# Attention row maxima from the float16 high parts in 32-row tiles, as one burst per round, with seven query chunks of 192, 384 and five times 512

## The chip, the cores and the metric

The kernel runs as one program on all 8 cores of one Trainium2 chip, each core working on one of the 8 images of the batch. The time is device microseconds from start to end of the slowest core.

## The reference

The input is 8 images of 56 x 56 positions with 64 channels. Each image goes through a normalisation, a squared-similarity mixing over all positions, a conformer block (feed-forward, attention, convolution, feed-forward) and a mixture of 16 experts. The change is in the attention, over T = 3136 positions, with 4 heads of 16 channels:

```python
scores = jnp.einsum('bhqd,bhkd->bhqk', q, k) * hd ** (-0.5)
...
idx = jnp.arange(T)[:, None] - jnp.arange(T)[None, :] + (T - 1)
bias = rel_bias[idx].transpose(2, 0, 1)
attn = jax.nn.softmax(scores + bias[None], axis=-1)
o = jnp.einsum('bhqk,bhkd->bhqd', attn, v).transpose(0, 2, 1, 3).reshape(B, T, D)
return o @ out_w.T + out_b
```

The softmax needs, for each query and head, a number near the row's maximum that is subtracted ahead of the exponential. Any number close enough to the maximum gives the same result, since the division by the row's sum takes it out again.

## The kernel before

**Operands.** Queries and keys of a head, with the position bias written as 16 more features, are 32 rows. They are projected for all four heads at once, so that head h stands on rows 32h to 32h + 31, and are kept in float16 as a high part (Q4 and K4, which are the memory of Z2 and of G) and a low part. DMAs then spread them over QB and KB, where each head has 96 rows: high x high, high x low and low x high in one product. Two further rows of QB (96 and 97) hold the negated maximum of each query, which a score matmul thus subtracts by itself.

**Chunks and rounds.** The queries are cut into chunks (AWIDTHS, line 30): 192, 256, 320, 384, 448, 512, 512, 512. Within a chunk the kernel walks over the 25 key tiles of 128 keys; one step over a key tile is called a round here. A round has, on TensorE (PE), four score matmuls (line 935, one for each head, 128 keys x the chunk's width), each into one of three PSUM banks (seven in the last chunk); on ScalarE (ACT) four exponentials of them (line 972); and on PE the values of the round three before (line 906): four float32 matmuls, each with the 32 value columns of a head, on four column groups of the array, which add into bank 7. A float32 matmul is two passes, so one block of values shows eight records. Score n waits until the exponential of score n - 3 has freed its bank.

**Maximum pass.** The maxima of chunk m are made during chunk m - 1. The keys are cut into 7 groups of 448, the queries into tiles of 128. A maximum step (pe_max_step, line 673) is two matmuls, a pair of heads, of 128 queries x 448 keys into two banks, 3 and 4 or 5 and 6, in turn; VectorE (DVE) reduces both banks with one instruction (line 685) into pmx. A step may not start before DVE has read the step before last, from the same banks (semaphore max_read). Where a chunk's width is no multiple of 128, the last 64 queries of all four heads make one step (line 678). A 512-wide chunk takes 7 x 8 = 56 steps, a 384-wide one 42. The first 21 rounds of chunk i make the steps of chunk i + 1 that are still to be done, and its last four rounds (TURN_TILES) the first of chunk i + 2: ahead(m) is 4/25 of the steps of chunk m - 1. When all steps of a chunk are read, DVE takes the maximum over the key groups (dve_max_of_chunk, lines 693 to 699), PE turns it into rows (pe_max_rows, line 707) near the end of the chunk, and ACT copies these into QB (line 718).

**Order.** PE runs a list written out by hand, in order. ORDER (line 884) says what a round is: digits are scores of heads, a, b and c are thirds of the round's maximum steps, V is the block of values, v and w its two halves by columns. Below 448 columns a round is `0aV1b2c3`, from 448 on `0av1b2w3c`, and in the last chunk, which has no maximum pass beside it, `V0123`. steps_at shares the steps out as evenly as whole numbers allow. DVE copies the output of a finished chunk out of bank 7 (dve_copy, line 976) between two maximum steps; the first block of values of the next chunk waits for that (semaphore o_copied).

Of the kernel before, what the change touches and what calls it, by code (L numbers as in the profile page):

```python
# [17 lines left out]
T = SIDE * SIDE  # L18
# [6 lines left out]
KT = (T + 127) // 128  # L25
KDUP = 128 * KT - T
HEADS, HD = 4, 16
QC = 448
NQC = T // QC
AWIDTHS = [192, 256, 320, 384, 448, 512, 512, 512]  # L30
NAC = len(AWIDTHS)
AT0 = [sum(AWIDTHS[:i]) for i in range(NAC + 1)]
AW = max(AWIDTHS)
ATILE, HTILE = 128, 64
QT = AW // ATILE
assert AT0[NAC] == T and all(w % HTILE == 0 for w in AWIDTHS)
FK = 2
FB = 2 * FK
TAPS = 31
# [34 lines left out]
def build(nc, x, tables, trig, iota, sel, params, dw, w_conv, w_f1u, w_f1d, w_f2u, w_f2d,  # L74
          wqk, wv, wo, w_pw1, w_pw2, w_gate, b_gate, w_e1, w_e2, w_e3, out):
    with ExitStack() as ctx:
# [571 lines left out]
        def steps_of(m):  # L648
            return NQC * steps_per_kc(m)
# [7 lines left out]
        def pe_max_step(pe, m, p):  # L657
            g = steps_before(m) + p
            kc, n = divmod(p, steps_per_kc(m))
            keys, bank = slice(QC * kc, QC * (kc + 1)), 3 + 2 * (g % 2)  # L660

            pe.wait_ge(max_read[g % 2], g // 2 + 1)

            def operands(h, queries):
                if m:
                    return QB[0:MROW, h, queries], KB[0:MROW, h, keys]
                return QM[:, h, queries], K4[:, keys]

            if n < HEADS // 2 * full_tiles(m):
                t, pair = divmod(n, 2)  # L670
                for e in range(2):
                    q, k = operands(2 * pair + e, slice(AT0[m] + ATILE * t, AT0[m] + ATILE * (t + 1)))
                    mm = pe.matmul(ps[:, bank + e, 0:QC], q, k, start=True, stop=True)  # L673
            else:
                for h in range(HEADS):
                    half = slice(HTILE * (h % 2), HTILE * (h % 2 + 1))
                    q, k = operands(h, slice(AT0[m + 1] - HTILE, AT0[m + 1]))
                    mm = pe.matmul(ps[half, bank + h // 2, 0:QC], q, k, start=True, stop=True)
            mm.then_inc(max_ready, 1)
# [196 lines left out]
        with nc.Block() as block:  # L876
            NEXP = KT * HEADS
            LAG = 3
            LAST = NAC - 1
            LAST_SLOTS = 7  # L880
            TURN_TILES = 4


            ORDER = ["0aV1b2c3" if w < 448 else "0av1b2w3c" for w in AWIDTHS[:-1]] + ["V0123"]

            def turn(i):

                return KT - TURN_TILES

            def ahead(m):  # L890

                return steps_of(m - 1) * (KT - turn(m - 2)) // KT if 2 <= m < NAC else 0

            def pe_values(pe, i, k, part):
                whole = part == "V" or k in (0, KT - 1)
                if whole and part == "w":
                    return
                if part != "w":
                    if k == 0:

                        pe.wait_ge(o_copied, i + 1)
                    pe.wait_ge(exp_ready, i * NEXP + (EXP_SLOTS + HEADS * (k + 1)))
                w = AWIDTHS[i]
                half = slice(0, w) if whole else slice(0, w // 2) if part == "v" else slice(w // 2, w)
                for h in range(HEADS):
                    mm = pe.matmul(ps[32 * h:32 * h + 32, 7, half], V[:, k, 32 * h:32 * h + 32], PR[:, k % PV_SLOTS, h, half],  # L906
                                   start=(k == 0), stop=(k == KT - 1))
                if part != "v" or whole:
                    mm.then_inc(o_part, 1)


            ROWS_N = HEADS * (KT - 1)

            def score_bank(i, n):

                return n % LAST_SLOTS if i == LAST else (n + (n >= ROWS_N)) % EXP_SLOTS

            def pe_scores(pe, i, j, h):
                n = HEADS * j + h

                if n < EXP_SLOTS:
                    pe.wait_ge(exp_ready, i * NEXP + min(n + 2, EXP_SLOTS))
                elif i == LAST:
                    if n >= LAST_SLOTS:
                        pe.wait_ge(exp_ready, i * NEXP + (n + 1 + EXP_SLOTS - LAST_SLOTS))
                elif ROWS_N <= n < ROWS_N + EXP_SLOTS - 1:
                    pe.wait_ge(exp_ready, i * NEXP + (n + 2))
                elif n == ROWS_N + EXP_SLOTS - 1:

                    pe.wait_ge(mq_ready, i * HEADS + 2 * HEADS)  # L930
                else:
                    pe.wait_ge(exp_ready, i * NEXP + (n + 1))
                if j == 0:
                    pe.wait_ge(mq_ready, i * HEADS + (h + 1))
                pe.matmul(ps[:, score_bank(i, n), 0:AWIDTHS[i]], KB[0:MROW + 2, h, key0(j):key0(j) + 128],  # L935
                          QB[0:MROW + 2, h, chunk(i)], start=True, stop=True).then_inc(st_ready, 1)

            def steps_at(i, j, part):

                if j < turn(i):  # L940
                    m, first, end, k, of = i + 1, ahead(i + 1), steps_of(i + 1), 3 * j + part, 3 * turn(i)
                else:
                    m, first, end, k, of = i + 2, 0, ahead(i + 2), 3 * (j - turn(i)) + part, 3 * (KT - turn(i))
                return m, range(first + k * (end - first) // of, first + (k + 1) * (end - first) // of)

            def pe_chunk(pe, i):
                for j in range(KT):
                    for what in ORDER[i]:
                        if what in "0123":
                            pe_scores(pe, i, j, int(what))  # L950
                        elif what in "abc":
                            m, steps = steps_at(i, j, "abc".index(what))
                            for p in steps:
                                pe_max_step(pe, m, p)
                        elif j >= LAG:
                            pe_values(pe, i, j - LAG, what)
                        elif i:
                            pe_values(pe, i - 1, KT + j - LAG, what)
                    if i < LAST and j == KT - 2:
                        pe.wait_ge(exp_ready, i * NEXP + (ROWS_N + 1))  # L960
                        pe_max_rows(pe, i + 1, ROWS_N % EXP_SLOTS)

            def act_chunk(act, i):
                for j in range(KT):
                    if j == KT - 1 and i < LAST:
                        act_max_rows(act, i + 1, ROWS_N % EXP_SLOTS)

                    act.wait_ge(o_part, i * KT + (j + 1))
                    for h in range(HEADS):
                        n = HEADS * j + h  # L970
                        act.wait_ge(st_ready, i * NEXP + (n + 1))
                        act.activation(PR[:, j % PV_SLOTS, h, 0:AWIDTHS[i]], ps[:, score_bank(i, n), 0:AWIDTHS[i]], ACT.Exp).then_inc(exp_ready, 1)  # L972

            def dve_copy(dve, i):
                dve.wait_ge(o_part, i * KT + (KT + PV_SLOTS))
                dve.tensor_copy(OS[:, chunk(i)], ps[:, 7, 0:AWIDTHS[i]]).then_inc(o_copied, 1)  # L976

            @block.tensor
            def _(pe):

                pe.wait_ge(high_landed, 16 * 4 * HEADS)
                pe.wait_ge(low_landed, 16 * 2 * HEADS)
                for i in range(NAC):
                    pe_chunk(pe, i)
                for k in range(KT - LAG, KT):
                    pe_values(pe, LAST, k, "V")

            @block.scalar
            def _(act):
                act.preload_act_table_set(LN_EXP)  # L990
                for i in range(NAC):
                    act_chunk(act, i)

            @block.vector
            def _(dve):
                for m in range(1, NAC):
                    begin = ahead(m)

                    copy_at = begin + (3 * LAG - 2) * (steps_of(m) - begin) // (3 * turn(m - 1))
                    for p in range(begin, steps_of(m)):  # L1000
                        if p == copy_at and m > 1:
                            dve_copy(dve, m - 2)
                        dve_max_step(dve, m, p)
                    dve_max_of_chunk(dve, m)
                    if m < LAST:
                        for p in range(ahead(m + 1)):
                            dve_max_step(dve, m + 1, p)
                for i in range(LAST - 1, NAC):
                    dve_copy(dve, i)
# [576 lines left out]
```

## Time and profile before

| | us |
|---|---|
| median of 3 runs | 1166.01 |
| the 3 runs | 1083.13, 1200.63, 1166.01 |
| profiled execution: span of the slowest core (core 1) | 1082.3 |
| spans of all cores | 1076.7 to 1082.3 |
| PE busy | 1002.3 |
| DVE busy | 714.5 |
| ACT busy | 702.2 |
| attention, from the first score to the last exponential | 478.7 |

The profiled execution's time is its span, 1082.3 us, with less than 1 us around it: the lowest of the three runs is 1083.13 us. What the profile tells therefore belongs to executions like the lowest one, and not to those that the median stands for. A PE record's length is its latency: matmuls follow each other faster than that, so the distance from one start to the next tells what one costs.

### The profile page before, as it was taken

The numbers are of one execution on the slowest core, as the hardware profiler recorded it, in microseconds if no ns is written. First come the engines' busy times: TensorE is split into PE (matmuls) and PEld (weight loads), VectorE is DVE, ScalarE is ACT, GpSimd is POOL, SyncE is SP. The second block draws the span as 40 slices with busy tenths as digits, with TensorE's granted clock in tenths as the row PEclk, the third lists the DMA queues.
The fourth block names the chain that finished last, engine by engine and source line by source line (L and its number), as shares of the span: only waits on it lengthen the run. The fifth ranks groups of instructions, "written<-read, shape, count | busy, mean of one in ns | idle before, by whom it ended". The sixth has DMA issues, their size and how long they took to land. (4 is left out here: it accounts for less than half of the span.)

```text
span 1082.3 us, 15877 instructions; the slowest of 8 cores (1076.7 to 1082.3 us)
## 1 busy us (share of the span) xinstructions
PE 1002.3 (93%) x6120; PEld 389.6 (36%) x6120; DVE 714.5 (66%) x929; ACT 702.2 (65%) x1390; POOL 170.1 (16%) x127
## 2 busy tenths in 40 slices
PE   4979999899599999999999999999999498899998
PEld 3433333343343433333333333322245244333333
DVE  3676666426598888887887778730159727866665
ACT  3534555677377777777777787789873386555554
POOL 0677000004200000000000000000109101233332
PEclk9999999998899999999999999999999699999999
DMA  7000000000800000000000000000000000000000
GB/s 221 5 1 1 1 1 1 0 1 1 179 2 1 2 1 1 1 1 1 1 1 1 2 1 1 2 1 2 1 0 1 0 1 1 5 5 5 5 5 10
DMA packets 10507, 12.72 MB, mean 12 GB/s; under 512 B 7904, under 2 KB 8736, under 8 KB 10144
## 3 DMA queue, kind: packets, MB, share of 16 engines
q1 hardware_dynamic: 9760, 9.46, 3.5%
q0 software_dynamic: 384, 1.61, 0.7%
q8 instruction: 48, 0.79, 0.3%
q10 hardware_dynamic: 288, 0.66, 0.2%
q14 instruction: 27, 0.22, 0.1%
HBM read 6.09 MB, written 0.80 MB: 6 GB/s over the span
## 5 line engine op out<-in xcount | busy, mean ns | idle before, releaser
L972 ACT ACTIVATE PR<-ps 128x512 f32<-128x512 f32 (+5 forms) x800 | 359.9, 508 | 105.8 <-PE ps L935 95.3
L685 DVE TENSOR_REDUCE pmx<-ps 128x2 f32<-128x896 f32 x343 | 361.2, 1088 | 86.1 <-PE ps L673 78.6
L935 PE MATMUL ps<-QB,KB 98*128 98x512 f16 (+5 forms) x800 | 224.4, 336 | 16.2 <-DMA KB<-G 8.7
L906 PE MATMUL ps<-PR,V 128*32 128x256 f32 (+6 forms) x2152 | 188.6, 423 | 0.4 <-DVE XHL L976 0.4
L673 PE MATMUL ps<-KB,QB 96*128 96x448 f16 x616 | 168.9, 355 | 0.4 <-DVE pmx L685 0.4
L444 DVE TENSOR_TENSOR PR<-PR 128x784 f32<-128x784 f32 x100 | 108.4, 1089 | 59.1 <-ACT PR L535 58.8
L935 PEld LDWEIGHTS ps<-QB,KB 98*128 98x128 f16 x800 | 68.9, 97 | 197.8 <-ACT PR L972 133.2
L535 ACT ACTIVATE PR<-ps 128x784 f32<-128x784 f32 x100 | 82.3, 825 | 85.7 <-PE ps L425 85.7
L1116 PE MATMUL ps<-XHL,e 128*128 128x448 f16 x448 | 103.9, 355 | 0.0
L1197 DVE TENSOR_TENSOR PR<-PR,ps 128x448 f32<-128x448 f32 x112 | 69.3, 621 | 49.2 <-ACT PR L1166 49.2
L1166 ACT ACTIVATE PR<-ps 128x448 f32<-128x448 f32 x112 | 60.8, 545 | 62.7 <-PE ps L1116 62.2
L410 PE MATMUL ps<-PR,V 128*64 128x392 f32 x400 | 88.4, 521 | 7.8 <-DVE PR L444 7.8
L425 PE MATMUL ps<-XHL,QB 128*128 128x392 f16 x400 | 84.1, 334 | 1.1 <-PEq L239 0.9
L1440 POOL TENSOR_SCALAR X<-X,par 128x392 f32<-128x392 f32 x4 | 5.1, 1286 | 500.0 <-POOLq L876 500.0
L906 PEld LDWEIGHTS ps<-PR,V 128*32 128x32 f32 x2152 | 42.5, 108 | 93.3 <-ACT PR L972 47.2
L1210 POOL TENSOR_TENSOR PR<-PR 128x448 f32<-128x448 f32 x48 | 54.5, 1136 | 119.6 <-DVE PR L1186 119.6
L673 PEld LDWEIGHTS ps<-KB,QB 96*128 96x128 f16 x616 | 59.9, 99 | 29.2 <-DVE pmx L685 1.8
L1116 PEld LDWEIGHTS ps<-XHL,e 128*128 128x128 f16 x448 | 40.5, 98 | 57.6 <-DVE PR L1197 27.4
L1038 PE MATMUL ps<-PR,e 128*64 128x448 f32 x224 | 55.1, 570 | 3.7 <-DVE PR L1186 3.7
L425 PEld LDWEIGHTS ps<-XHL,QB 128*128 128x128 f16 x400 | 31.2, 98 | 75.4 <-issue 55.2
L976 DVE COPY XHL<-ps 128x512 f32<-128x512 f32 (+5 forms) x8 | 4.5, 558 | 61.8 <-PE ps L906 61.8
L1403 DVE SCALAR_TENSOR_TENSOR G<-PR,dw_sb,G 128x1568 f32<-128x1568 f32 x12 | 40.9, 3411 | 0.4
(214 smaller groups left out, 899.9 us busy)
## 6 DMA issues: line engine op xcount, KB each, us to landing
KB<-in_w_e SPq DMA_DIRECT2D x2, 1024.0 KB, 9.2
QB<-Z SPq DMA_DIRECT2D x8, 196.0 KB, 7.0
KB<-G SPq DMA_DIRECT2D x8, 196.0 KB, 8.3
xt<-in_x SPq DMA_DIRECT2D x2, 392.0 KB, 7.3
KB<-XHL POOLq DMA_DIRECT2D x4, 196.0 KB, 6.8
QB<-XHL POOLq DMA_DIRECT2D x4, 196.0 KB, 9.7
out<-V SPq DMA_DIRECT2D x7, 112.0 KB, 2.0
tab<-in_tables ACTq DMA_DIRECT2D x1, 576.0 KB, 4.2
```

Source lines behind the costliest of these rows:

```text
L410: mm = pe.matmul(ps[64 * h:64 * h + 64, 6 + i % 2, 0:CH], T0[:, k, :], SM[:, k % NSM, CH * h:CH * (h + 1)], start=(k == 0), stop=(k == KT ...
L425: mm = pe.matmul(ps[:, 2 * s + h, 0:CH], XK[:, key0(j):key0(j) + 128], XHL[:, part, ds(i * CH + HALF * h, CH)], start=(part == 0), stop=(p ...
L444: dve.tensor_tensor(SM[:, j % NSM, :], r, r, ALU.mult).then_inc(simsq_ready, 1)
L535: act.activation(RL[:, j % RELU_SLOTS, :].rearrange("p (h n) -> p h n", h=2), ps[:, 2 * s:2 * s + 2, 0:CH], ACT.Relu).then_inc(relu_ready, 1)
L673: mm = pe.matmul(ps[:, bank + e, 0:QC], q, k, start=True, stop=True)
L685: dve.tensor_reduce(pmx[:, 2 * n:2 * n + 2, kc:kc + 1], ps[:, 3 + 2 * (g % 2):5 + 2 * (g % 2), 0:QC], AX.X, ALU.max).then_inc(max_read[g % ...
L906: mm = pe.matmul(ps[32 * h:32 * h + 32, 7, half], V[:, k, 32 * h:32 * h + 32], PR[:, k % PV_SLOTS, h, half], start=(k == 0), stop=(k == KT ...
L935: pe.matmul(ps[:, score_bank(i, n), 0:AWIDTHS[i]], KB[0:MROW + 2, h, key0(j):key0(j) + 128], QB[0:MROW + 2, h, chunk(i)], start=True, stop ...
L972: act.activation(PR[:, j % PV_SLOTS, h, 0:AWIDTHS[i]], ps[:, score_bank(i, n), 0:AWIDTHS[i]], ACT.Exp).then_inc(exp_ready, 1)
L1116: mm = pe.matmul(ps[:, 2 * s + k, 0:QC], w[:, e, :], XHL[:, part, ds(i * QC, QC)], start=(part == 0), stop=(part == 1))
L1166: act.activation(SL[:, e % NH, :], ps[:, 2 * hidden_slot(i, e), 0:QC], ACT.Silu).then_inc(gsilu_ready, 1)
L1197: dve.tensor_tensor(HB[:, e % NH, :], SL[:, e % NH, :], ps[:, 2 * hidden_slot(i, e) + 1, 0:QC], ALU.mult).then_inc(hid_ready, 1)
```

## The change

It has four parts.

1. For chunks after the first, a maximum step takes the high parts alone, straight from Q4 and K4: 32 rows of a head, at rows 32h, in place of the 96 rows of QB and KB. The four heads of a query tile then stand on four different row groups of the array. The maximum lacks the low parts' share; the scores themselves are as before.
2. A round is `01V2ab3`: all its maximum steps are issued one after the other between the third and the fourth score. They are shared out over two parts a round (PARTS) and not three.
3. The block of values is never halved.
4. The chunks are 192, 384 and five times 512: seven in place of eight. Steps of 64 queries are left in the first chunk alone. The number of maximum steps stays 343.

```diff
-AWIDTHS = [192, 256, 320, 384, 448, 512, 512, 512]
+AWIDTHS = [192, 384, 512, 512, 512, 512, 512]
...
             def operands(h, queries):
                 if m:
-                    return QB[0:MROW, h, queries], KB[0:MROW, h, keys]
+                    rows = slice(SCORE_ROWS * h, SCORE_ROWS * (h + 1))
+                    return Q4[rows, queries], K4[rows, keys]
                 return QM[:, h, queries], K4[:, keys]
...
-            ORDER = ["0aV1b2c3" if w < 448 else "0av1b2w3c" for w in AWIDTHS[:-1]] + ["V0123"]
+            PARTS = "ab"
+            ORDER = ["01V2ab3" for w in AWIDTHS[:-1]] + ["V0123"]
...
-            def pe_values(pe, i, k, part):
-                whole = part == "V" or k in (0, KT - 1)
-                if whole and part == "w":
-                    return
-                if part != "w":
-                    if k == 0:
-
-                        pe.wait_ge(o_copied, i + 1)
-                    pe.wait_ge(exp_ready, i * NEXP + (EXP_SLOTS + HEADS * (k + 1)))
+            def pe_values(pe, i, k):
                 w = AWIDTHS[i]
-                half = slice(0, w) if whole else slice(0, w // 2) if part == "v" else slice(w // 2, w)
+                if k == 0:
+
+                    pe.wait_ge(o_copied, i + 1)
+                pe.wait_ge(exp_ready, i * NEXP + (EXP_SLOTS + HEADS * (k + 1)))
                 for h in range(HEADS):
-                    mm = pe.matmul(ps[32 * h:32 * h + 32, 7, half], V[:, k, 32 * h:32 * h + 32], PR[:, k % PV_SLOTS, h, half],
+                    mm = pe.matmul(ps[32 * h:32 * h + 32, 7, 0:w], V[:, k, 32 * h:32 * h + 32], PR[:, k % PV_SLOTS, h, 0:w],
                                    start=(k == 0), stop=(k == KT - 1))
-                if part != "v" or whole:
-                    mm.then_inc(o_part, 1)
+                mm.then_inc(o_part, 1)
...
-                    m, first, end, k, of = i + 1, ahead(i + 1), steps_of(i + 1), 3 * j + part, 3 * turn(i)
+                    m, first, end, k, of = i + 1, ahead(i + 1), steps_of(i + 1), len(PARTS) * j + part, len(PARTS) * turn(i)
```

On PE, in the middle of a 512-wide chunk before the change. L935 is a score, L673 x2 a maximum step and L906 x4 half a block of values:

```order
L935 MATMUL ps<-QB,KB 128x512
L673 MATMUL ps<-KB,QB 128x448 x2
L935 MATMUL ps<-QB,KB 128x512
L906 MATMUL ps<-PR,V 32x256 x4
L935 MATMUL ps<-QB,KB 128x512
L673 MATMUL ps<-KB,QB 128x448 x2
L935 MATMUL ps<-QB,KB 128x512
L906 MATMUL ps<-PR,V 32x256 x4
```

The same place after the change. L931 is a score, L903 x4 a whole block of values, L674 x4 two maximum steps and L674 x6 three; G and Z2 are K4 and Q4:

```order
L674 MATMUL ps<-G,Z2 128x448 x6
L931 MATMUL ps<-QB,KB 128x512 x3
L903 MATMUL ps<-PR,V 32x512 x4
L931 MATMUL ps<-QB,KB 128x512
L674 MATMUL ps<-G,Z2 128x448 x4
L931 MATMUL ps<-QB,KB 128x512 x3
L903 MATMUL ps<-PR,V 32x512 x4
L931 MATMUL ps<-QB,KB 128x512
L674 MATMUL ps<-G,Z2 128x448 x4
```

Steps that stood apart between scores and values are now a burst of two or three; the next score stands behind the burst. In the first 21 rounds of a 512-wide chunk six bursts have three steps (eight in the 384-wide one, none in the first chunk).

On DVE, around the copy of a finished chunk in a 512-wide chunk after the change (L686 is the reduction of a maximum step, L694 to L700 the end of a chunk's maximum, L972 the copy):

```order
L694 TENSOR_REDUCE mx<-pmx 128x16
L696 TENSOR_SCALAR mx<-mx 128x16
L698 CAST XM<-mx 128x16
L700 TENSOR_TENSOR XM<-mx,XM 128x16
L686 TENSOR_REDUCE pmx<-ps 128x2 x13
L972 COPY XHL<-ps 128x512
L686 TENSOR_REDUCE pmx<-ps 128x2 x43
```

The copy has kept its place, after the 13th step of a chunk. On PE that step is now the first of the third round's burst, and the values that wait for the copy are in the fourth round.

## Rows read from the trace of the kernel before

**Rows 1.** The page: TensorE busy over the span; the costliest group of VectorE.
```profile
PE 1002.3 (93%) x6120; PEld 389.6 (36%) x6120; DVE 714.5 (66%) x929; ACT 702.2 (65%) x1390; POOL 170.1 (16%) x127
L685 DVE TENSOR_REDUCE pmx<-ps 128x2 f32<-128x896 f32 x343 | 361.2, 1088 | 86.1 <-PE ps L673 78.6
```
**Rows 2.** Windows, one a chunk (192; 384; 512, 512, 512 wide), and all eight's sum.
```profile
core 1: us, PE busy (x) PEld busy (x) DVE busy (x) ACT busy (x) POOL busy (x), PEclk, DMA share, GB/s
296.80:335.10 38.30, 37.27 (x349) 17.67 (x349) 33.45 (x36) 28.90 (x104) 0.00 (x0) 0.93 0.01 1
...
434.30:497.00 62.70, 61.38 (x434) 20.69 (x436) 53.53 (x56) 45.89 (x104) 0.00 (x0) 1.00 0.00 1
...
570.20:647.90 77.70, 76.72 (x616) 24.84 (x617) 60.55 (x62) 60.49 (x104) 0.00 (x0) 1.00 0.00 1
647.90:726.00 78.10, 76.54 (x606) 23.84 (x604) 52.79 (x54) 60.12 (x105) 0.00 (x0) 0.98 0.00 1
726.00:775.50 49.50, 49.50 (x307) 11.64 (x305) 0.69 (x1) 49.29 (x100) 0.00 (x0) 1.00 0.00 1
sum 478.70, PE 470.05 PEld 160.85 DVE 347.31 ACT 374.27 POOL 0.00; mean PE 58.76 PEld 20.11 DVE 43.41 ACT 46.78 POOL 0.00
```
**Rows 3.** Timeline, 512 wide: a round of three steps, then one of two.
```profile
608.25 0.39 PE L935 MATMUL ps<-QB,KB 98*128 98x512 f16 x1
...
611.61 0.39 PE L935 MATMUL ps<-QB,KB 98*128 98x512 f16 x1
...
613.09 0.39 PE L935 MATMUL ps<-QB,KB 98*128 98x512 f16 x1
...
613.32 0.54 PE L673 MATMUL ps<-KB,QB 96*128 96x448 f16 x2
...
613.70 0.38 PE L935 MATMUL ps<-QB,KB 98*128 98x512 f16 x1
613.90 1.09 DVE L685 TENSOR_REDUCE pmx<-ps 128x2 f32<-128x896 f32 x1 [0.40 <-PE ps L673]
...
614.01 0.64 PE L906 MATMUL ps<-PR,V 128*32 128x256 f32 x8
...
614.58 0.39 PE L935 MATMUL ps<-QB,KB 98*128 98x512 f16 x1
...
617.56 0.39 PE L935 MATMUL ps<-QB,KB 98*128 98x512 f16 x1
```
**Rows 4.** Timeline, last chunk: four scores and a whole block of values.
```profile
727.45 1.04 PE L935 MATMUL ps<-QB,KB 98*128 98x512 f16 x4
...
728.42 1.06 PE L906 MATMUL ps<-PR,V 128*32 128x512 f32 x8
...
729.41 0.82 PE L935 MATMUL ps<-QB,KB 98*128 98x512 f16 x3
```
**Rows 5.** Timeline, first chunk (192 wide): values, then scores.
```profile
303.30 0.53 PE L906 MATMUL ps<-PR,V 128*32 128x192 f32 x8
...
303.76 0.26 PE L935 MATMUL ps<-QB,KB 98*128 98x192 f16 x1
...
304.24 0.46 PE L935 MATMUL ps<-QB,KB 98*128 98x192 f16 x3
```
**Rows 6.** Timeline, maximum pass of the first chunk: DVE back to back, PE waiting.
```profile
271.29 2.09 DVE L685 TENSOR_REDUCE pmx<-ps 128x2 f32<-128x896 f32 x2 [0.28 <-PE ps L673]
...
273.43 0.36 PE L673 MATMUL ps<-G,PR 128*128 128x448 f16 x1 [0.37 <-DVE pmx L685]
```
**Rows 7.** Timeline, end of a 512-wide chunk: maximum rows, their copies, the waiting score.
```profile
642.85 0.44 PE L707 MATMUL ps<-ident,XM 128*32 128x128 f16 x16
...
643.38 2.43 ACT L718 ACTIVATE QB<-ps 2x512 f16<-2x512 f32 x4 [0.21 <-PE ps L707]
...
645.86 0.39 PE L935 MATMUL ps<-QB,KB 98*128 98x512 f16 x1 [0.98 <-ACT QB L718]
```
**Rows 8.** Windows at the start of the last chunk on core 1, and on core 5.
```profile
721.80:725.20 3.40, 3.40 (x18) 0.59 (x18) 0.00 (x0) 2.13 (x4) 0.00 (x0) 0.51 0.00 0
...
714.50:718.00 3.50, 1.95 (x20) 0.54 (x19) 0.00 (x0) 3.38 (x7) 0.00 (x0) 1.00 0.00 0
```

More of the change, by code:

```diff
@@ L35 @@
 QT = AW // ATILE
-assert AT0[NAC] == T and all(w % HTILE == 0 for w in AWIDTHS)
+assert AT0[NAC] == T and AWIDTHS[0] % HTILE == 0 and all(w % ATILE == 0 for w in AWIDTHS[1:])
 FK = 2
@@ L940, in steps_at @@
                 if j < turn(i):
-                    m, first, end, k, of = i + 1, ahead(i + 1), steps_of(i + 1), 3 * j + part, 3 * turn(i)
+                    m, first, end, k, of = i + 1, ahead(i + 1), steps_of(i + 1), len(PARTS) * j + part, len(PARTS) * turn(i)
                 else:
-                    m, first, end, k, of = i + 2, 0, ahead(i + 2), 3 * (j - turn(i)) + part, 3 * (KT - turn(i))
+                    m, first, end, k, of = i + 2, 0, ahead(i + 2), len(PARTS) * (j - turn(i)) + part, len(PARTS) * (KT - turn(i))
                 return m, range(first + k * (end - first) // of, first + (k + 1) * (end - first) // of)
@@ L950, in pe_chunk @@
                             pe_scores(pe, i, j, int(what))
-                        elif what in "abc":
-                            m, steps = steps_at(i, j, "abc".index(what))
+                        elif what in PARTS:
+                            m, steps = steps_at(i, j, PARTS.index(what))
                             for p in steps:
@@ L955, in pe_chunk @@
                         elif j >= LAG:
-                            pe_values(pe, i, j - LAG, what)
+                            pe_values(pe, i, j - LAG)
                         elif i:
-                            pe_values(pe, i - 1, KT + j - LAG, what)
+                            pe_values(pe, i - 1, KT + j - LAG)
                     if i < LAST and j == KT - 2:
@@ L985, in _ @@
                 for k in range(KT - LAG, KT):
-                    pe_values(pe, LAST, k, "V")
+                    pe_values(pe, LAST, k)
             @block.scalar
```

## The prediction

> **What bounds the kernel now.** I first read the page: PE is busy for 93% of the span, DVE and ACT for two thirds, and DVE's largest group is the reduction of the maximum steps [rows 1]. The change touches only the attention, so I cut that into one window a chunk. In each of them PE is busy to within 2 us, while DVE and ACT have room: in a 512-wide chunk of 77.7 us PE works 76.7, DVE 60.6, ACT 60.5 [rows 2]. Busy PE may still be a PE that waits, so I then read single rounds in the timeline. In the 512-wide chunk PE goes from one item to the next without a gap that a semaphore explains: score to maximum step 0.22 us (613.09 to 613.32), the step's two matmuls 0.38 (to 613.70), score to half a block of values 0.31, that half 0.57 (614.01 to 614.58) [rows 3]. With four scores, two halves and two steps this is 4 x 0.22 + 2 x (0.57 + 0.09) + 2 x 0.38 = 2.96 us, and the round from 614.58 to 617.56 took 2.98; a round with a third step took 3.36 (608.25 to 611.61), 0.38 more [rows 3]. The 0.09 is what a block of values costs at its entrance: 0.31 less a score's own 0.22. So PE's work, item by item, is the time of a round. DVE would need only 2 x 1.00 us in it: back to back its reductions start 2.09 - 1.09 = 1.00 us apart [rows 6]. The last chunk, with no maximum pass, takes 1.97 us a round (727.45 to 729.41 on the rounded rows) and is limited in the same way [rows 4].
>
> **Part 3, whole blocks of values.** A whole 512-column block takes 0.99 us (728.42 to 729.41) [rows 4], two halves 2 x 0.57 + 0.09 for the second entrance = 1.23. This saves 0.24 us a round.
>
> **Part 1, four row groups.** The trace before has no matmul on 32-row groups. The nearest row is the block of values: four matmuls on four column groups, whose eight records fill 0.64 us together where each pass of 256 columns takes some 0.24 [rows 3]; the four run side by side. I take the same for row groups: the two matmuls of a step at once, and both steps of a burst at once. A 448-column matmul then costs 0.19 us (half of the 0.38 of a step that runs one after the other) for all four. The bounds are 0 saved (the four one after the other, 0.76 us a burst) and 0.57 saved. But a block on other groups has an entrance, 0.09 us, and an exit: halves of 256 columns take 0.57 and wholes of 512 0.99 to 1.00, so columns cost 0.43 per 256 and 0.14 us are fixed [rows 3, 4]. A burst of two steps thus takes 0.09 + 0.19 + 0.14 = 0.42 us against 0.77 before.
>
> The Trainium skill (TensorE: Matmul & The Clock Gate, Measured speedup vs the span model) states 3.07 times for four row groups and not 4. By it, as an estimate, a burst's pass would be 4 / 3.07 x 0.19 = 0.24 us, and the whole change some 5 us worse than the sum below.
>
> **Part 2, the burst, and the wait that it adds.** PE's own work from one burst to the next, at 512: 0.33 (burst and exit) + 3 x 0.22 (scores 3, 0, 1) + 0.09 + 1.00 (values) + 0.22 + 0.09 (score 2, entrance) = R = 2.39 us, 0.59 less than 2.98. Now DVE's side. A reduction starts 0.04 us after the pair's end, which is 0.35 + 0.04 = 0.39 after the matmul's start (613.90 against 613.32 + 0.54) [rows 3]; two run for 1.00 + 1.09; and PE goes on 0.05 after a read ends (273.43 against 271.29 + 2.09) [rows 6]. So the second bank pair of a burst is free 2.53 us after the burst began. Of two consecutive rounds one runs R and the other ends at that wait, on average (2.39 + 2.53) / 2 = 2.46 us for a round of two steps.
> A third step needs the banks of the first, which are free 0.39 + 1.09 + 0.05 = 1.53 us after the burst began. PE takes its list in order: behind that step wait score 3, the next round's scores and values, and ACT behind them. The round takes 1.53 + 2.39 = 3.92 us against 3.36 before. This is where most of the gain goes.
> The fourth round of a chunk has a wait of its own: DVE reduces the first step of the third round's burst (to 1.48 us after its start), copies 512 columns for about 0.55 (end at 2.0), and the values that need it would stand at 1.1: 0.95 us lost in each of chunks 2 to 5 (chunk 1's copy is of 192 columns and hidden). The four small instructions that end a chunk's maximum stand between two reductions: about 0.4 us.
> ACT hides: four exponentials fit in the last chunk's 1.97 us [rows 4]. At a chunk's end it doesn't: the copies of the maximum rows take 2.43 us and a score waits for them [rows 7]; before, this and the rows cost some 1.7 us a chunk over plain rounds, and since less PE work stands beside it now I take 2.5.
>
> **Part 4, the chunks.** 322 steps are spread over less uniform work. The sum (chunks counted from 0):
> - Chunk 0 (192 wide) now carries 48 steps and not 32. R is only 0.33 + 3 x 0.10 + 0.09 + 0.46 + 0.10 + 0.09 = 1.37 us (0.46 for values, 303.30 to 303.76 [rows 5]), so DVE's 2 x 1.00 us set the round: 21 x 2.00 + about 8 for the last four = 50.0. Before 38.3 [rows 2].
> - Chunk 1 (384): R = 1.95 (values 0.79, between the 0.46 of 192 and the 1.00 of 512 columns; scores 0.16). Rounds of two (1.95 + 2.53) / 2 = 2.24, of three 3.48: 8 x 3.48 + 17 x 2.24 + 2.5 + 0.4 = 68.8. Before 62.7 [rows 2].
> - Chunks 2 to 4 (512): 6 x 3.92 + 19 x 2.46 + 2.5 + 0.95 + 0.4 = 74.1 each, 222.3. Before 77.7.
> - Chunk 5: the last four rounds have no steps. Before, chunk 6 spent 21 rounds in 15 x 2.98 + 6 x 3.36 = 64.9 and the rest of its 78.1, 13.2, in the last four; these save 4 x 0.24: 12.2. So 6 x 3.92 + 15 x 2.46 + 0.95 + 12.2 = 73.6.
> - Chunk 6, unchanged: 49.5.
> The sum is 464.2 against 478.7 [rows 2]: 14.5 us saved. With some tenths a round for exponentials that come late behind the third score, I take 13, so 1083.1 - 13 = 1070 us, for an execution like the profiled one. That is 13 of 1083; the shown median of 1166.01 is of executions that take longer than the profiled one, and the number doesn't speak for those.
>
> **Bounds.** If the third step of a burst held nothing up, a 512-wide chunk would be 6 x 2.58 + 19 x 2.39 + 2.5 = 63.4 and the attention about 415: 1020 us. If the four row groups ran one after the other, see the first rival.
>
> **The rivals.**
> *A, slower: row groups don't overlap.* Each 448-column matmul keeps its 0.19 us. Then R = 2.39 + 0.57 = 2.96 at 512, above DVE's wait; three steps take 4.29 (the pair ends 0.19 later, twice). 6 x 4.29 + 19 x 2.96 + 3.0 = 85.0 for chunks 2 to 4; chunk 0 57, chunk 1 78, chunk 5 83, last 49.5: 522.5, 44 us more, 1127. It decides as soon as a burst of two costs more than about 0.8 us in place of 0.42. For it: no row shows 32-row groups, and the entrance and exit come on top. Against it: the values' column groups.
> *B, weights one after another.* The matmuls overlap but their four weight loads, 0.1 us each, don't: the last starts 0.3 late, R = 2.69, three steps 4.12, a 512-wide chunk 78.5; about 1091.
> *C, DVE sets every round.* Bursts of three cost little, because reductions start earlier than I think: 1020 to 1040, from the bound above. For it: DVE's 56 x 1.00 us are far below 74. Against it: the wait for the same bank pair is in the code, and 1.09 us of reading can't be passed.
> *D, the clock.* PE now waits 1.2 us in each of 32 bursts of three. Before, after nearly 2 us of waiting at the start of the last chunk, PE's granted clock was at half (0.51, so 1.2 of 2.4 GHz) in the window on core 1, and that round took 1.5 us more than on core 5; core 5 had the same wait and kept 1.00, and the chunk ends with waits of 1.0 us kept 1.00 too [rows 2, 7, 8]. If every burst did it, 48 us: 1118. The Trainium skill (TensorE: Matmul & The Clock Gate, What's actually happening) says that idleness halves the clock; by these rows waits as short as 1.2 us seldom do.
>
> **How the numbers follow.** Forecast 0.59; A 0.12, B 0.12, C 0.10, D 0.07. The forecast's own range is 1058 to 1084 (0.1 us a round either way, over 143 rounds). The range 1045 to 1104 leaves out A and most of D above, and most of C below. A measurement of this kernel tells about 2%, 21.7 us, from no change: faster holds C and the lower fifth of the forecast, 0.24; slower holds A, D and little of B, 0.20; within 2% 0.56.
>
> **What would show it.** Right: in 512-wide chunks rounds of some 2.4 to 2.5 and 3.9 us with six of the latter in 21; PE waiting about 1.1 to 1.2 us for the reduction in those; the four matmuls of a burst starting within some tens of ns; chunk 0 near 50 us with DVE back to back. Wrong: matmuls of a burst 0.19 apart (A) or 0.1 apart (B), long rounds below 3.4 us (C), granted clock below 1.00 inside the chunks (D), or an ACT that waits less than PE and sets the rounds itself.

## The result

The changed kernel takes 1091.07 us (median of 4 runs, 1086.61 to 1225.33). Against the kernel before its time is 1.0059 times as long, 95% interval 1.0038 to 1.0079: slower by 0.6%, where 1.2% less was forecast. Here as in the experiments the ratio, and not the two medians, is the comparison: some executions of either kernel are disturbed and are left out of it. The profiled execution has a span of 1084.6 us on core 5, against 1082.3 before.

The page of the changed kernel, TensorE's work and the granted clock in 40 slices of the span:

```profile
PE 963.2 (89%) x5236; PEld 340.8 (31%) x5236; DVE 709.2 (65%) x924; ACT 678.9 (63%) x1286; POOL 170.1 (16%) x127
...
PEclk9999999998855698999999999999999699999999
```

Before, PE was busy for 93% [rows 1]. It is now busy for 39 us less, and the span is no shorter. The clock row has a new dip in slices 12 to 14. One window a chunk (192; 384; five of 512) on core 5:

```profile
296.00:356.20 60.20, 58.48 (x385) 18.91 (x385) 48.84 (x51) 29.23 (x103) 0.00 (x0) 0.50 0.00 1
356.20:427.80 71.60, 60.10 (x434) 17.00 (x432) 61.10 (x64) 46.17 (x105) 0.00 (x0) 0.91 0.00 1
427.80:503.30 75.50, 66.60 (x428) 16.12 (x428) 59.65 (x62) 56.51 (x105) 0.00 (x0) 0.96 0.00 1
503.30:577.10 73.80, 64.31 (x428) 16.01 (x428) 59.58 (x62) 56.65 (x105) 0.00 (x0) 1.00 0.00 1
577.10:652.30 75.20, 65.77 (x428) 16.14 (x428) 59.60 (x62) 56.72 (x105) 0.00 (x0) 0.98 0.00 1
652.30:727.60 75.30, 65.43 (x420) 15.65 (x420) 52.59 (x55) 56.77 (x105) 0.00 (x0) 0.98 0.00 1
727.60:777.00 49.40, 49.40 (x308) 11.99 (x308) 0.69 (x1) 49.01 (x101) 0.00 (x0) 1.00 0.00 1
```

Columns as in [rows 2]: the stretch and its length, busy time of PE, PEld, DVE, ACT and POOL, then the granted clock. Chunk 0 runs at 0.50, so at 1.2 GHz, from end to end; before it had 0.93 [rows 2]. It takes 60.2 us where 50.0 were predicted. The one chunk of this core with a maximum pass whose clock is 1.00 throughout takes 73.8, predicted 74.1. The others have a stretch at half clock at their start and take 75.2 to 75.5.

In the middle of a 512-wide chunk, a round of three steps and the next with two:

```profile
608.78 0.39 PE L931 MATMUL ps<-QB,KB 98*128 98x512 f16 x1
...
609.10 0.51 PE L674 MATMUL ps<-G,Z 32*128 32x448 f16 x4
...
609.50 3.09 DVE L686 TENSOR_REDUCE pmx<-ps 128x2 f32<-128x896 f32 x3 [0.31 <-PE ps L674]
...
610.66 0.36 PE L674 MATMUL ps<-G,Z 32*128 32x448 f16 x2 [1.04 <-DVE pmx L686]
610.95 0.82 PE L931 MATMUL ps<-QB,KB 98*128 98x512 f16 x3
...
611.70 1.06 PE L903 MATMUL ps<-PR,V 128*32 128x512 f32 x8
...
612.70 0.39 PE L931 MATMUL ps<-QB,KB 98*128 98x512 f16 x1
...
613.02 0.37 PE L674 MATMUL ps<-G,Z 32*128 32x448 f16 x4
...
613.32 0.84 PE L931 MATMUL ps<-QB,KB 98*128 98x512 f16 x3
```

The row at 613.02 is a burst of two steps: four matmuls fill 0.37 us together, where two of the old ones, one behind the other, filled 0.54 [rows 3]. They run side by side, and the next score starts 0.30 us after them. The row at 610.66 is the third step, 1.56 us after the first: PE had stood idle for 1.04 us until DVE had read the banks.

### The profile page after: what moved, and what is told of

The parts are those of the page before. It is cut to its first block and busy times, and to the rows that moved or that the text cites. A ratio compares the mean times of both kernels' runs of the same rounds, so it can differ in the third digit from the quotient of the medians.

```text
span 1084.6 us, 13968 instructions; the slowest of 8 cores (1080.1 to 1084.6 us)
## 1 busy us (share of the span) xinstructions
PE 963.2 (89%) x5236; PEld 340.8 (31%) x5236; DVE 709.2 (65%) x924; ACT 678.9 (63%) x1286; POOL 170.1 (16%) x127
## 5 line engine op out<-in xcount | busy, mean ns | idle before, releaser
L968 ACT ACTIVATE PR<-ps 128x512 f32<-128x512 f32 (+2 forms) x700 | 337.7, 545 | 133.9 <-PE ps L931 128.5
L686 DVE TENSOR_REDUCE pmx<-ps 128x2 f32<-128x896 f32 x343 | 356.5, 1087 | 95.9 <-PE ps L674 93.2
L931 PE MATMUL ps<-QB,KB 98*128 98x512 f16 (+2 forms) x700 | 205.4, 380 | 18.8 <-DMA KB<-G 8.6
L903 PE MATMUL ps<-PR,V 128*32 128x512 f32 (+2 forms) x1400 | 179.5, 589 | 3.5 <-DVE XHL L972 3.5
L444 DVE TENSOR_TENSOR PR<-PR 128x784 f32<-128x784 f32 x100 | 108.4, 1089 | 59.2 <-ACT PR L535 58.8
L931 PEld LDWEIGHTS ps<-QB,KB 98*128 98x128 f16 x700 | 56.6, 100 | 227.2 <-ACT PR L968 163.4
L674 PE MATMUL ps<-G,Z 32*128 32x448 f16 x644 | 87.3, 395 | 37.3 <-DVE pmx L686 37.1
L1206 POOL TENSOR_TENSOR PR<-PR 128x448 f32<-128x448 f32 x48 | 54.6, 1137 | 119.5 <-DVE PR L1182 119.5
L674 PEld LDWEIGHTS ps<-G,Z 32*128 32x128 f16 x644 | 24.9, 92 | 86.8 <-DVE pmx L686 53.0
L903 PEld LDWEIGHTS ps<-PR,V 128*32 128x32 f32 x1400 | 29.1, 113 | 62.8 <-issue 44.7
L972 DVE COPY XHL<-ps 128x512 f32<-128x512 f32 (+2 forms) x7 | 4.3, 617 | 60.1 <-PE ps L903 60.1
```

The source lines that it names most:

```text
L444: dve.tensor_tensor(SM[:, j % NSM, :], r, r, ALU.mult).then_inc(simsq_ready, 1)
L686: dve.tensor_reduce(pmx[:, 2 * n:2 * n + 2, kc:kc + 1], ps[:, 3 + 2 * (g % 2):5 + 2 * (g % 2), 0:QC], AX.X, ALU.max).then_inc(max_read[g % ...
L903: mm = pe.matmul(ps[32 * h:32 * h + 32, 7, 0:w], V[:, k, 32 * h:32 * h + 32], PR[:, k % PV_SLOTS, h, 0:w], start=(k == 0), stop=(k == KT - 1))
```

## Experiments

Each experiment is an edit of the changed kernel unless the text says otherwise. Chunk times are from one chunk's first exponential to the next one's, which is up to 0.2 us away from the windows above. Where a range is given for a run, it is that of the eight cores of its profiled execution. A number with a ratio is the run's median; differences to the changed kernel go by the ratios. The question of the first five: why does the clock stay at half in chunk 0?

**e1: each score of chunk 0 twice.**

```diff
-                pe.matmul(ps[:, score_bank(i, n), 0:AWIDTHS[i]], ...
-                          ...).then_inc(st_ready, 1)
+                for _ in range(2 if i == 0 else 1):
+                    mm = pe.matmul(ps[:, score_bank(i, n), 0:AWIDTHS[i]], ...
+                                   ...)
+                mm.then_inc(st_ready, 1)
```

> The changed kernel with each score matmul of chunk 0 issued twice (the same product into the same bank), 100 matmuls more. Theory S (sparse work): in chunk 0 PE waits for DVE in every round and is too sparsely used for its clock to rise after the DMA wait; with more work beside it the clock rises within some rounds. Chunk 0 falls from 60.2 us to 52 to 54 (R = 1.37 + 0.4, so (1.77 + 2.53)/2 = 2.15 us a round), granted clock near 1.00, total 7 to 9 us below the changed kernel: work is added and the time falls. Rival N (32-row matmuls don't count for the clock, whatever stands beside them): the clock stays at half in chunk 0 and the added scores cost up to 0.3 us a round: total 0 to 8 us above the changed kernel.

Ratio to the kernel before 1.0058 (1.0036 to 1.0079), as the changed kernel's own. The time fits rival N's lower end, the clock neither theory. It does rise, but late: on the cores between 24 and 44 us after it had fallen ahead of the attention, against 75 to 85 us in the changed kernel, and on every core it falls again for 7 to 17 us at the end of the chunk. Chunk 0 takes 55.9 to 61.4 us. What the clock gives back, the 100 added matmuls take. That the clock stays at half whatever stands beside the 32-row matmuls is thus too strong.

**e2: 96 rows for the steps that run in chunk 0.** The edit takes the 42 steps of chunk 1, which fill the first 21 rounds; the six steps of chunk 2 in the last four rounds stay at 32 rows.

```diff
+                    if m == 1:
+                        return QB[0:MROW, h, queries], KB[0:MROW, h, keys]
                     return Q4[rows, queries], K4[rows, keys]
```

> The changed kernel, but the maximum steps of chunk 1, which run in chunk 0, take the 96 rows of QB and KB as before. S and N both expect the clock to rise: each step costs 0.38 us of PE one after the other, R = 1.37 - 0.42 + 0.76 = 1.7, 2.1 us a round, chunk 0 some 52 us, total 8 us below the changed kernel. A third view, that chunk 0 is slow for DVE's sake and not the clock's, expects no change: 60 us.

1082.37 us, ratio 0.9986 (0.9970 to 1.0002), 8 us below the changed kernel as expected. Chunk 0 takes 52.6 to 54.6 us. Its clock rises 17 to 24 us after it fell ahead of the attention, and falls once more near the chunk's end, where the steps have 32 rows again, for 14 to 20 us. In e7 below, where those have 96 too, six of eight cores show a fall there, of 3 to 7 us, and two none. A window inside chunk 0 on core 5:

```profile
320.00:330.00 10.00, 9.13 (x82) 3.75 (x80) 10.00 (x11) 5.54 (x20) 0.00 (x0) 1.00 0.01 2
```

DVE works without a gap (10.00 of 10), as the prediction had it for chunk 0: rounds of 2.0 us. The same steps with three times the rows, their matmuls one after the other, make the chunk faster.

**e3: warm-up while PE waits for the DMAs.**

```diff
+                for _ in range(22):
+                    pe.matmul(ps[:, 3, 0:QC], Q4[:, 0:128], K4[:, 0:QC], start=True, stop=True)
                 pe.wait_ge(high_landed, 16 * 4 * HEADS)
```

> The changed kernel with 22 matmuls of 448 columns into a free bank while PE waits for the DMAs ahead of the attention (8.6 us of waiting). If the clock is only slow to rise from half under sparse work but holds once it is up, chunk 0 starts at 1.00 and stays: 50 us, total 10 to 13 below the changed kernel. If sparse work also lets it fall again, it goes back to half within chunk 0 and the gain is under 3 us.

1094.02 us, ratio 1.0085 (1.0055 to 1.0115); chunk 0 59.2 to 60.0 us. The clock was up when the attention began (at 292 to 297 us) and fell back to half at 296 to 302 on every core, to stay there for 61 to 72 us (on core 0 for 24, and then again for 41). So the changed chunk 0 also loses a clock that it is given; the second of the two outcomes.

**e4: the 32-row matmuls of chunk 0 twice.**

```diff
-                for e in range(2):
+                for e in (0, 1, 0, 1) if m == 1 else (0, 1):
```

> The changed kernel with the two 32-row matmuls of each maximum step of chunk 1 (run in chunk 0) issued twice, 84 steps' worth in place of 42, all on 32-row groups. S: it is the share of time in which PE works that counts, and 0.37 us more of it in each round at half clock brings the clock up as in the first kernel: chunk 0 52 to 54 us. N: 32-row matmuls don't count, the clock stays at half: chunk 0 60 to 66 us.

1093.87 us, ratio 1.0097 (1.0080 to 1.0114); chunk 0 68.1 us on all cores, the clock at half for 89 to 92 us. Theory S falls: more work of this kind on PE didn't bring the clock up.

**e5: the same 32 rows, all heads on one row group.** QB and KB hold the same high parts on rows 0 to 31 for every head. The products are those of the changed kernel; only their place in the array differs, and they can't run side by side.

```diff
+                    if m == 1:
+                        return QB[0:SCORE_ROWS, h, queries], KB[0:SCORE_ROWS, h, keys]
                     return Q4[rows, queries], K4[rows, keys]
```

> The changed kernel, but the maximum steps that run in chunk 0 take the same 32 high rows of each head from QB and KB, where all heads stand on rows 0 to 31: the same products, all on one row group, so one after the other (0.37 us a matmul at half clock) as in the kernel with 96 rows. If the share of time in which PE works decides the clock, it rises as with 96 rows, some 17 us after the DMAs' wait began, and chunk 0 takes 52 to 54 us. If the rows that work count, PE is as busy and the clock stays at half: 2 x 0.37 x 2 in place of 0.37 a round, chunk 0 65 to 75 us.

1105.67 us, ratio 1.0208 (1.0164 to 1.0252). Chunk 0 takes 76.8 us on all cores. The same stretch as above, on core 1, and two rows of its timeline:

```profile
320.00:330.00 10.00, 10.00 (x50) 3.09 (x50) 6.47 (x7) 3.32 (x12) 0.00 (x0) 0.50 0.01 2
```
```profile
321.79 1.67 PE L676 MATMUL ps<-KB,QB 32*128 32x448 f16 x4
...
323.39 0.66 PE L933 MATMUL ps<-QB,KB 98*128 98x192 f16 x3
```

Four matmuls now take 1.60 us until the next score (321.79 to 323.39): one after the other at half clock. This is the sharpest pair of the study. e2 and e5 run the same list of matmuls of the same columns, from the same tiles, one after the other; they differ in 96 or 32 rows. With 96 the granted clock was 1.00 with PE busy for 9.13 of 10 us, with 32 it was 0.50 with PE busy all the time. The two can also be compared where both are still at half clock, in the first rounds of chunk 0, e2 on core 5 and e5 on core 1:

```profile
296.60:305.20 8.60, 8.39 (x36) 3.41 (x35) 6.27 (x6) 4.07 (x15) 0.00 (x0) 0.50 0.01 2
```
```profile
296.70:305.30 8.60, 8.39 (x34) 2.51 (x32) 6.27 (x6) 3.74 (x14) 0.00 (x0) 0.50 0.01 2
```

PE is busy for 8.39 of 8.60 us in both; behind this stretch the clock of e2 is up and that of e5 is not. So in this chunk PE's busy time didn't decide the clock, and the rows made the difference. What rule stands behind it these runs don't tell.

The next three ask for the price of the other parts.

**e6: the kernel before, values whole throughout (part 3 alone).**

```diff
-            ORDER = ["0aV1b2c3" if w < 448 else "0av1b2w3c" for w in AWIDTHS[:-1]] + ["V0123"]
+            ORDER = ["0aV1b2c3" for w in AWIDTHS[:-1]] + ["V0123"]
```

> The kernel before with part 3 alone: the block of values whole in every chunk (order 0aV1b2c3 throughout). By the items' prices 0.24 us a round in the chunks of 448 and 512, 23 rounds each, 4 chunks: 22 us, 1061, rounds of 2.74 and 3.12 at 512. A rival: the third score comes 0.5 us later and ACT's exponentials behind it, so that a part of it comes back as waits for ACT: 5 to 15 us.

1077.89 us, ratio 0.9939 (0.9918 to 0.9961): 7 us. The expectation of 22 us had miscounted: the kernel before has three chunks with halved values (448, 512, 512) and not four, so by its own price it should have said 17. In the profile chunks of 73.2 and 77.7 us take 70.7 and 74.8 us. Some rounds are at 2.73 us as priced, but 12 of the first 21 rounds of a 512-wide chunk take 3.09 or 3.12, where only six have a third step. Their timeline has the reason, on core 7:

```profile
591.06 3.09 DVE L685 TENSOR_REDUCE pmx<-ps 128x2 f32<-128x896 f32 x3 [0.64 <-PE ps L673]
...
592.22 0.55 PE L673 MATMUL ps<-KB,QB 96*128 96x448 f16 x2 [0.16 <-DVE pmx L685]
592.70 0.16 PEld L906 LDWEIGHTS ps<-PR,V 128*32 128x32 f32 x8 [0.37 <-ACT PR L972]
```

The b and c of one round and the a of the next stand within 1.8 us, and the last of them waits for its banks. The gain comes back in part as a wait, but for DVE and not for ACT as the rival had it.

**e7: 96 rows in every chunk (part 1 undone).**

```diff
-                    return Q4[rows, queries], K4[rows, keys]
+                    return QB[0:MROW, h, queries], KB[0:MROW, h, keys]
```

> The changed kernel with 96-row steps everywhere (part 1 undone; burst, whole values and chunks kept). Steps run one after the other but need no change of row groups: rounds at 512 of 4 x 0.22 + 1.09 + 2 x 0.38 = 2.73 for two steps and 4.07 for three, 79 us a chunk against 74 to 75; chunk 0 about 53 with the clock up. About 488 us for the attention, total 5 to 10 above the changed kernel. If the clock is the larger part of part 1's price, the total is equal to the changed kernel or below.

1100.22 us, ratio 1.0153 (1.0135 to 1.0171): 9 to 10 us above the changed kernel. Rounds at 512 take 2.73 and 4.09 us, expected 2.73 and 4.07, a 512-wide chunk without a fall of the clock 78.8 to 79.6; chunk 0 52.8 to 54.3, its clock up after 17 to 20 us. At full clock part 1 is thus worth some 5 us in a 512-wide chunk, and it costs 6 to 7 in chunk 0. It costs clock at the chunks' ends as well: at the starts of chunks 2 to 5 the eight cores together show 26 falls to half clock in the changed kernel and 3 in e7.

**e8: no burst of three.** In a round with three steps the first is issued behind score 0, with 96 rows (the next score starts 0.39 us after it, the price of a step before).

```diff
-            PARTS = "ab"
-            ORDER = ["01V2ab3" for w in AWIDTHS[:-1]] + ["V0123"]
+            PARTS = "cab"
+            ORDER = ["0c1V2ab3" for w in AWIDTHS[:-1]] + ["V0123"]
...
+                extra = max(len(steps) - 2, 0)
+                return m, (steps[:extra], steps[extra:extra + 1], steps[extra + 1:])[part]
```

> The changed kernel, but no burst has three steps: where a round has a third one it is issued first, behind score 0, with 96 rows (order 0c1V2ab3). By the wait for the banks 0.4 us is saved for each of the 32 bursts of three, 12 us: a round of three and the next together 5.99 at 512 in place of 6.3 to 6.4. If the wait only moves to the place behind score 0 with all its length, nothing is saved.

1073.24 us, ratio 0.9903 (0.9885 to 0.9921), 17 us below the changed kernel's median. PE on core 0, one such round:

```profile
607.58 0.39 PE L676 MATMUL ps<-G,Z 32*128 32x448 f16 x4
...
607.90 0.61 PE L933 MATMUL ps<-QB,KB 98*128 98x512 f16 x2
607.98 3.09 DVE L688 TENSOR_REDUCE pmx<-ps 128x2 f32<-128x896 f32 x3 [0.43 <-PE ps L676]
...
609.13 0.55 PE L676 MATMUL ps<-KB,QB 96*128 96x448 f16 x2 [0.62 <-DVE pmx L688]
...
609.52 0.38 PE L933 MATMUL ps<-QB,KB 98*128 98x512 f16 x1
```

The third step still waits, 0.62 us in place of 1.04, but two scores, 0.43 us of work, are now ahead of it. A long round takes 3.42 to 3.55 us in place of 3.92, and a chunk of 512 at full clock 71.6 in place of 73.8. Chunk 0 keeps its 60.3. With 1.2 us in chunk 1 and 2.2 in each of chunks 2 to 5 this is an estimated 10 us at full clock. The rest of the 17 is clock: the falls at the starts of chunks 2 to 5 are 6 in place of 26. Whether the shorter wait or the 96 rows of the third steps prevents them isn't separated.

**e9: e8 and e2 together.**

> The kernel with the third step apart (e8), and 96 rows for the steps that run in chunk 0 (e2). If the two losses, the wait for the banks in bursts of three and the clock in chunk 0, are separate, the gains add: chunk 0 52.7, chunks 2 to 4 71 to 72, attention 458 to 460, total 1064 to 1067. If more clock drops at the chunks' ends come instead, 1070 or more.

1065.68 us, ratio 0.9821 (0.9804 to 0.9839): 1.8% below the kernel before, the fastest of the runs together with e10. Chunk 0 takes 52.6 to 54.6 us, chunks 3 and 4 71.6. The two losses are separate and their removals add up.

**e10: e9, with the copy one step earlier on DVE.**

```diff
-                    copy_at = begin + (3 * LAG - 2) * (steps_of(m) - begin) // (3 * turn(m - 1))
+                    copy_at = begin + (3 * LAG - 2) * (steps_of(m) - begin) // (3 * turn(m - 1)) - 1
```

> As e9, with the copy of the finished chunk one maximum step earlier on DVE (before the first step of the third round's burst, in place of behind it). The fourth round's values then don't wait: its 4.99 us fall to about 3.9 and less, 0.95 us for each of chunks 2 to 5: 3 to 4 us below e9. A rival: DVE now waits for the block of values ahead of the copy, and the steps behind it come late by as much: no gain.

1066.21 us, ratio 0.9842 (0.9824 to 0.9859), not told apart from e9. The fourth round fell from 4.12 to 3.62 us, but only 0.3 a chunk was left at full clock (71.3 against 71.6), and in the profile every core has one or two stretches at half clock in chunks 3 to 5, where e9 has none. Whether the earlier copy is a gain stays open.

**e11: the kernel before with the new chunks (part 4 alone).**

```diff
-AWIDTHS = [192, 256, 320, 384, 448, 512, 512, 512]
+AWIDTHS = [192, 384, 512, 512, 512, 512, 512]
```

> The kernel before with part 4 alone (192, 384, 5 x 512; 96 rows, old order, halved values at 512). Rounds as before at each width (2.98 and 3.36 at 512, 77.7 a chunk); chunk 0 with 48 steps of 96 rows: DVE's 2.0 to 2.1 us a round, 52 us; chunk 1 with 58 steps about 65; 52 + 65 + 3 x 77.7 + 77.9 + 49.2 = 477, total within 3 us of before. The clock is up in chunk 0 as in the kernel before. If the chunks themselves were the loss, chunk 0 would be 60 and the total 8 above before.

Ratio 1.0027 (1.0016 to 1.0039), 3 us above the kernel before. Chunk 0 takes 51.4 to 53.6, chunk 1 67.1 (expected 65), then 77.4 and 78.0; the clock rises 14 to 20 us after it fell, 10 to 14 in the kernel before. The new chunks alone cost 3 us, and chunk 0 isn't slow for being 192 wide with 48 steps.

## Why the prediction was wrong

The attention of core 5 took 481.0 us in the windows above, 16.8 more than the 464.2 of the sum (before, 478.7 [rows 2]).

- **What failed: the clock in chunk 0.** The step was "DVE's 2 x 1.00 us set the round: 21 x 2.00 + about 8 ... = 50.0". It priced PE's items at full clock and put a time at half clock at nothing, although [rows 2] have 0.93 for this chunk before: it already began at half. In the changed kernel the clock stays there, and at half clock PE's items are too long for DVE to set the round:

```profile
329.96 0.34 PE L931 MATMUL ps<-QB,KB 98*128 98x192 f16 x1
...
332.58 0.34 PE L931 MATMUL ps<-QB,KB 98*128 98x192 f16 x1
...
333.45 2.09 DVE L686 TENSOR_REDUCE pmx<-ps 128x2 f32<-128x896 f32 x2 [0.53 <-PE ps L674]
...
334.86 0.34 PE L931 MATMUL ps<-QB,KB 98*128 98x192 f16 x1
```

  DVE waits for PE, and rounds alternate between 2.62 and 2.27 us (2.00 were predicted), 60.2 in all. That is 10.2 of the 16.8. Chunk 1 begins at half clock too: 71.6 for 68.8, 2.8 more. e2 is the test: with 96 rows in chunk 0 the clock rises and the rounds are at 2.00 to 2.02. e11 shows that neither the width nor the number of steps does it, e5 that neither the four row groups nor PE's busy time do.
- **Rival D had the clock, but missed where most of it went.** It looked for the clock where PE waits, in bursts of three, and gave it 0.07. On seven of the eight cores the clock stayed at 1.00 in the middle of the chunks, where those are. On core 6 it did fall inside chunk 3, for 10.2 us, behind a wait for the copy and one in the next burst of three:

```profile
509.88 1.06 PE L903 MATMUL ps<-PR,V 128*32 128x512 f32 x8 [1.00 <-DVE XHL L972]
...
512.75 0.55 PE L674 MATMUL ps<-G,Z 32*128 32x448 f16 x2 [1.18 <-DVE pmx L686]
...
514.63 1.94 PE L903 MATMUL ps<-PR,V 128*32 128x512 f32 x8
516.50 0.61 PE L931 MATMUL ps<-QB,KB 98*128 98x512 f16 x1
```

  That chunk took 78.2 us. The same fall, 11 to 12 us into a 512-wide chunk, stands on two cores of e2, four of e3 and five of e5, and in none of the other runs. So waits may have cost the clock at one place of a chunk, but not in every burst; on the other seven cores waits of 0.88 to 1.00 and 1.19 us stand at the same two places and the clock held, so that the waits alone don't explain the fall. The larger loss was in chunk 0, where PE's records leave 1.7 us of 60.2 free. The Trainium skill (TensorE: Matmul & The Clock Gate, What's actually happening) ties the clock to how busy PE has been recently. The profile's busy share does not show it here: in e5 PE was busy for all of 10 us and had 0.50, and e2 had 1.00 with less. The measurement decides: a reader of the busy row alone would have taken the wrong kernel for the one with the faster clock.
- **A second, smaller miss: the chunks' ends.** Each of chunks 2, 4 and 5 took 1.1 to 1.7 us more than its 73.6 to 74.1. After the wait for the maximum rows' copies the clock falls on most cores, which it did before only ahead of the last chunk (and once, on core 4, at the end of chunk 0). With 96 rows in all steps (e7) these falls are 3 in place of 26, so the thinner steps have a part in them too. In the changed kernel on core 5:

```profile
575.53 0.39 PE L931 MATMUL ps<-QB,KB 98*128 98x512 f16 x1 [1.06 <-ACT QB L719]
...
577.13 0.98 PE L931 MATMUL ps<-QB,KB 98*128 98x512 f16 x2 [0.59 <-ACT PR L968]
578.05 1.94 PE L903 MATMUL ps<-PR,V 128*32 128x512 f32 x8
```

  The block of values takes 1.87 us to the next score (578.05 to 579.92) in place of 0.99. The prediction had the wait (2.5 us a chunk) and argued that waits as short as 1.2 us seldom cost the clock.
- **What held: the rounds.** R = 2.39 and the alternation about DVE's 2.53 gave 2.46 on average; measured are 2.37, 2.54, 2.40. The third step was to come 1.53 us after the first and the round to take 3.92; measured 1.56 and 3.92. The copy's wait was to add 0.95 us to the fourth round: in chunks 3 to 5 it took 4.91 to 5.00, where a round of three steps takes 3.92, and in chunk 2, whose copy is of 384 columns, 4.52 (there the prediction had the full 0.95 and 0.60 came). So bursts of three cost what the prediction said, and e8, which takes them apart, saves 2.2 us in a 512-wide chunk at full clock.
- **Row groups side by side (rivals A and B).** Four matmuls within 0.37 us decide against both. By the 3.07 that the prediction quoted from the Trainium skill (TensorE: Matmul & The Clock Gate, Measured speedup vs the span model) a burst and its exit would take 0.24 + 0.14 = 0.38 us, an estimate; the rows show 0.30, less even than the 0.33 of the sum. The rows don't part the pass from the exit; against 0.76 for the four one after the other (4 x 0.19) the whole is 2.5 times as fast.
- **Rival C** falls: three steps take 3.92, not under 3.4.
- **Part 3** was priced at 0.24 us a round within the new order, where the sum bears it out. e7, in the new order with the old steps, has it: 2.73 us for a round of two steps against 2.98. Alone in the old order (e6) less than half arrives, 7 of the 17 us that three chunks are worth.

What stays open: why 32-row matmuls leave the clock down in chunk 0 and not in the middle of the 512-wide chunks, which also have them beside longer scores and values. e1 shows that more 98-row work helps; nothing here measures how much is needed. Open too is why the falls inside a chunk come on some cores only.

## What to carry to other kernels

Price a matmul that is made thinner at both clocks: where rounds are short, fewer active rows can cost the clock that the whole stretch runs at, and the profile's granted clock, not PE's busy share, tells it. A burst on an in-order engine may be no longer than the buffers behind it: with two bank pairs, a third step held back everything queued behind it for the full time of a read, and moving it behind two scores brought 2.2 us in a 512-wide chunk at full clock. In the total it brought more than the thinner matmuls had (17 against 9 to 10 us), because the thinner matmuls lost clock and the move got some of it back. A cycle worked out from start-to-start distances, hand-over times and the number of buffers came out within 0.1 us a round; the miss was in the clock that it took for granted.

## What the hardware showed unexpectedly

- Clock and rows: 1.00 with 96-row steps and PE busy for 9.13 of 10 us; 0.50 with 32-row steps and PE busy for 10.00 of 10, whether on one row group (e5), on four (the changed kernel) or on four with each matmul issued twice (e4).
- The same at equal clock: in the first 8.60 us of chunk 0 PE was busy for 8.39 us with 96 rows (e2) and with 32 (e5), both at 0.50; only e2 rose then.
- A clock that a warm-up had raised was back at half within 4 to 6 us of the attention's start (e3).
- Four 32-row matmuls of 448 columns on four row groups took 0.30 us from their start to the next 98-row score's, with the way out of the row groups included.
- A wait of 1.00 us and one of 1.18 us, less than 3 us apart, stood ahead of a fall to half clock for 10.2 us on core 6 of the changed kernel; the seven cores with waits of 0.88 to 1.00 and 1.19 us at the same places kept 1.00 there.
